# Six buffers for the experts' weights, the output in pieces, and other orders at the edges of scan, convolution and Performer

**Profile.** The page is one execution under the profiler, slowest core; times in us unless marked ns, Lnnn a source line. Parts: engine busy times, 40 slices in busy tenths (PEclk is TensorE's granted clock), DMA queues, the critical chain, the costliest instruction groups (busy, mean ns, idle before and its releaser), DMA issues. The chain is left out here.

```text
span 10739.2 us, 163898 instructions
## 1 busy us (share of the span) xinstructions
PE 9045.1 (84%) x58878; PEld 4711.9 (44%) x58878; DVE 7542.2 (70%) x8522; ACT 6059.0 (56%) x12480; POOL 5837.1 (54%) x3881
## 2 busy tenths in 40 slices
PE   7888888988888777577688889989898998799987
PEld 3333333333333333466655555555555554433334
DVE  5999999999999998566566665555666564344442
ACT  4666667666676665111166666666666666333333
POOL 5888889888988887566433333322332331024441
PEclk8999999999999999788798999999999999899998
DMA  2222222222222222666500000000000000300004
GB/s 71 77 78 74 80 80 79 77 80 79 80 77 79 77 78 75 187 197 199 162 1 1 5 2 5 5 1 5 1 5 1 5 2 10 138 1 1 1 1 145
DMA packets 259098, 623.58 MB, mean 58 GB/s; under 512 B 26279, under 2 KB 114447, under 8 KB 255992
## 3 DMA queue, kind: packets, MB, share of 16 engines
q1 hardware_dynamic: 203672, 438.27, 12.5%
q0 software_dynamic: 51840, 169.91, 5.4%
q10 hardware_dynamic: 2784, 4.92, 0.1%
HBM read 572.09 MB, written 40.90 MB: 57 GB/s over the span
## 5 line engine op out<-in xcount | busy, mean ns | idle before, releaser
L978 POOL TENSOR_TENSOR a_dBu<-a_du,a_Bs 128x960 f32<-128x960 f32 (+1 forms) x1280 | 2714.6, 2144 | 222.0 <-DVE a_H L750 202.0
L750 DVE TENSOR_TENSOR_SCAN a_H<-a_pA,a_dBu 128x962 f32<-128x962 f32 (+1 forms) x1280 | 2654.7, 2074 | 107.6 <-ACT a_pA L919 56.4
L919 ACT ACTIVATE a_pA<-a_delta,a_al 128x480 f32<-128x480 f32 (+1 forms) x2560 | 1624.8, 639 | 1148.0 <-DVE a_H L750 1143.1
L541 PE MATMUL a_pY<-a_H,cst 128*128 128x480 f32 (+1 forms) x5120 | 2211.7, 553 | 34.4 <-ACT a_Y L936 34.1
L758 DVE TENSOR_TENSOR a_H<-a_H,a_pC 128x960 f32<-128x960 f32 (+1 forms) x1280 | 1396.1, 1091 | 81.4 <-PE a_pC L541 80.2
L541 PEld LDWEIGHTS a_pY<-a_H,cst 128*128 128x128 f32 x5120 | 975.1, 193 | 704.5 <-issue 538.5
L3433 POOL TENSOR_TENSOR e_P<-e_P 128x1024 f32<-128x1024 f32 (+1 forms) x240 | 454.5, 1918 | 958.3 <-ACT e_P L3404 953.8
L541 PE MATMUL a_pC<-a_stk,a_sel 96*128 96x480 bf16 (+1 forms) x1280 | 471.0, 368 | 514.6 <-DVE a_H L758 505.9
L1089 POOL DMA_INDIRECT b_gath<-b_tab,b_idx x648 | 613.2, 946 | 382.5 <-issue 175.8
L2459 POOL TENSOR_TENSOR c_KF<-c_KF,c_dg 128x1056 f32<-128x1056 f32 x192 | 386.0, 2011 | 673.5 <-DVE c_MX L2219 673.0
L3305 DVE TENSOR_REDUCE e_part<-e_slot 128x2 f32<-128x1024 f32 (+3 forms) x400 | 418.6, 1069 | 428.4 <-PE e_slot L3154 426.6
(11 more groups left out here) (481 smaller groups left out, 17678.6 us busy)
## 6 DMA issues: line engine op xcount, KB each, us to landing
a_Bs<-a_brows SPq DMA_DIRECT2D x512, 480.0 KB
a_Bs<-a_brows SPq DMA_DIRECT2D x128, 384.0 KB
d_W<-in_d_w SPq DMA_DIRECT2D x32, 1024.0 KB, 8.0
f_W<-in_f_w SPq DMA_DIRECT2D x32, 1024.0 KB, 7.7
b_tab<-b_TT SPq DMA_DIRECT2D x32, 576.0 KB
b_gath<-b_tab,b_idx POOLq DMA_INDIRECT x648
a_zt<-a_sz SPq DMA_DIRECT2D x36, 256.0 KB
a_sz<-a_zt SPq DMA_DIRECT2D x16, 480.0 KB
```

The source lines that it names most:

```text
L541: return pe.matmul(out, lhsT, rhs, start=start, stop=stop, skip_group_check=True)
L750: v.tensor_tensor_scan(span(H[:, g % NH, :], g), factors(g), span(dBu[:, g % ND, :], g), 0.0, ALU.mult, ALU.add).then_inc(S(kind), 1)
L919: s.activation(pA[:, k, at:at + z], delta[:, u % 2, h, 0:z], ACT.Exp, scale=al[:, o + 2 * d, h, n:n + 1]).then_inc(S(kind), 1)
L978: g.tensor_tensor(inner(dBu[:, i % ND, :], i), du[:, u % 2, :, 0:z], Bs[:, p % NB, i % 2, 0:z].unsqueeze(1).broadcast_to([128, 2, z]), ALU ...
```

**Old kernel.**

| phase | from, us | length, us | PE busy | DVE busy | ACT busy | POOL busy | PEclk | DMA share |
|---|---|---|---|---|---|---|---|---|
| a | 0 | 4288 | 3565.84 | 3978.66 | 2820.00 | 3646.94 | 0.99 | 0.24 |
| b | 4288 | 1034 | 685.55 | 637.97 | 183.75 | 613.25 | 0.80 | 0.65 |
| c | 5322 | 3858 | 3451.46 | 2263.80 | 2489.84 | 1122.41 | 0.94 | 0.02 |
| d | 9180 | 207 | 152.28 | 74.98 | 65.37 | 0.00 | 0.87 | 0.47 |
| e | 9387 | 1138 | 1036.60 | 511.87 | 434.82 | 454.46 | 0.95 | 0.01 |
| f and output | 10525 | 214 | 153.33 | 74.97 | 65.25 | 0.00 | 0.85 | 0.51 |

**Task.**

```python
probs = softmax(einsum('bsd,ed->bse', x, gate_w) + gate_b, axis=1)
vals, idx = top_k(probs.transpose(0, 2, 1), 8)            # 8 tokens per expert and image
pooled = einsum('bked,bke->bed', gathered, topv)          # one row of 128 per expert and image
h = gelu(einsum('ebd,edh->ebh', [pooled, 1], weight1))    # weight1: 64 x 129 x 512
out = einsum('ebh,eho->ebo', [h, 1], weight2)             # weight2: 64 x 513 x 128
outputs[b, idx] += out * topv                             # back to the chosen tokens
```

**Modification.** Five places change.

1. *End of a.* `back` leaves out the last three pieces of the last image. They are put behind the scan by `last_pieces`, which weaves the steps of one piece between those of the next; they may use the PSUM banks of the scan, which is over.

```diff
@@ -319,7 +319,7 @@
...
     def back(b):
-        for c in range(9):
+        for c in range(9 if b < B - 1 else 6):
             k = 9 * b + c
@@ -368,6 +368,32 @@
...
+    def last_pieces(k):
+        yield from one_by_one(centre(k), var(k), centre(k + 1), norm_out(k), var(k + 1), project(k), centre(k + 2),
+                              norm_out(k + 1), add_in(k), var(k + 2), project(k + 1), norm_out(k + 2), add_in(k + 1),
+                              project(k + 2), add_in(k + 2))
+
     def piece_of(k):
         return k % 9 if k // 9 < B - 1 else 8 - k % 9
@@ -471,6 +501,8 @@
...
+    banks.extend([((("hc", G),), 5)] + [((("scan", G),), k) for k in (2, 3, 4)])
+    drain(free_of_crowd(last_pieces(9 * B - 3)))
 
@@ -1027,7 +1059,7 @@
...
     first = pieces(0)
-    for piece in [first[12]] + first[0:6] + first[13:16] + first[6:12] + first[16:]:
+    for piece in first[0:2] + [first[12]] + first[2:6] + first[13:19] + first[6:12] + first[19:]:
         ph.put(*piece)
@@ -1061,24 +1097,29 @@
...
         def _(sy):
...
-                sy.dma_start(tv[b][48, :, 2:4, :].rearrange("x q c -> x (q c)"), zero[:, :]).then_inc(S("edge"), 16)
+
+            def edges(b):
+                sy.dma_start(tv[b][0, :, 0:2, :].rearrange("x q c -> x (q c)"), zero[:, :]).then_inc(S(f"edge{b}"), 16)
+                sy.dma_start(tv[b][48, :, 2:4, :].rearrange("x q c -> x (q c)"), zero[:, :]).then_inc(S(f"edge{b}"), 16)
                 for dst in (tv[b][1:49, 0, 0, :], tv[b][0:48, 0, 2, :], tv[b][1:49, 48, 1, :], tv[b][0:48, 48, 3, :]):
-                    sy.dma_start(dst, zero[0:48, 0:128]).then_inc(S("edge"), 16)
+                    sy.dma_start(dst, zero[0:48, 0:128]).then_inc(S(f"edge{b}"), 16)
+
+            edges(0)
             for b in range(B):
...
                     sy.wait_ge(S("rows_out"), 12 * b + 6 * part + 6)
-                    for dy in range(2):
+                    for dy in range(2 if b or not part else 1):
                         for dx in range(2):
-                            sy.dma_start(tv[b][1 - dy + y.start:1 - dy + y.stop, 1 - dx:49 - dx, 2 * dy + dx, :]
-                                         .rearrange("y x c -> x y c"), TT[:, y, :]).then_inc(S("table"), 16)
+                            store_rows(sy, b, y, dy, dx)
+                if b == 0:
+                    for later in range(1, B):
+                        edges(later)
...
         @block.gpsimd
         def _(g):
-            g.wait_ge(S("edge"), 16 * 6 * B)
             for b in range(B):
+                g.wait_ge(S(f"edge{b}"), 16 * 6)
                 g.wait_ge(S("index"), b + 1)
@@ -1093,7 +1134,6 @@
...
         def _(pe):
-            pe.wait_ge(S("load"), 80)
@@ -1106,6 +1146,7 @@
...
                     if r == 0 and t_end == 2:
+                        pe.wait_ge(S("load"), 80)
@@ -1211,6 +1247,12 @@
...
                     v.tensor_tensor(idx[:, bb, :], w[4], w[3], ALU.add).then_inc(S("index"), 1)
+                    if b == 0:
+                        v.wait_ge(S("bn_root"), 1)
+                        chained(v.reciprocal(bn[:, 0:1], bn[:, 0:1]))
@@ -1241,9 +1283,6 @@
...
                 s.dma_start(dst, src).then_inc(S("load"), 16)
-            s.wait_ge(S("load"), 80)
-            s.activation(bn[:, 0:1], col[:, 3:4], ACT.Sqrt, bias=K["eps5"]).then_inc(S("bn_root"), 1)
@@ -1253,6 +1292,10 @@
...
+                    if u == 11:
+                        s.wait_ge(S("rows_out"), 12)
+                        for dx in range(2):
+                            store_rows(s, 0, slice(24, 48), 1, dx)
@@ -1267,12 +1310,17 @@
...
                         s.wait_ge(S("offset_turned"), b)
+                    if b == 0 and r == 0:
...
+                    if b == 0:
+                        s.activation(bn[:, 0:1], col[:, 3:4], ACT.Sqrt, bias=K["eps5"]).then_inc(S("bn_root"), 1)
+                        s.preload_act_table_set(TABLE)
@@ -1886,6 +1934,7 @@
...
         def _(sy):
             sy.dma_start(W[:, 0, :], A["c_W"][0]).then_inc(S("weights0"), 16)
+            sy.wait_ge(S("load"), 32)
@@ -2137,9 +2188,7 @@
...
             v.tensor_copy(identh[:, :], ident).then_inc(S("made"), 1)
-            v.wait_ge(S("later"), 32)
-            v.tensor_copy(pick[:, :], sel).then_inc(S("made"), 1)
-            v.wait_ge(S("made"), 7)
@@ -2260,6 +2309,9 @@
...
                     n, c = key
+                    if n == 0 and upto(kind, n, c) == 1:
+                        v.wait_ge(S("later"), 32)
@@ -2310,9 +2362,8 @@
...
             s.dma_start(kon[:, :, :], A["c_kon"]).then_inc(S("later"), 16)
+            s.wait_ge(S("load"), 32)
             s.dma_start(sincos[:, :, :], A["c_sc"]).then_inc(S("sincos"), 16)
-            s.preload_act_table_set(TABLE)
-            s.wait_ge(S("load"), 32)
             for kind, key in ph.order:
@@ -2484,10 +2535,10 @@
...
 
-def experts(nc, A, X, K, name):
...
     ph = Phase(nc, name)
     S = ph.sem
-    E, GE, NB = 64, 4, 4
+    E, GE, NB = 64, 4, 6
@@ -2501,8 +2552,13 @@
...
     PT = LG[:, :, :].rearrange("p r (t n) -> p r t n", n=128)
-    W1 = ph.sb("W1", [128, NB, GE, 512])
-    W2 = ph.sb("W2", [128, NB, GE, 4, 128])
+    W1 = ph.sb("W1", [128, NB - 2, GE, 512])
+    W2 = ph.sb("W2", [128, NB - 2, GE, 4, 128])
+    spare = XT[:, :, :].rearrange("p (r t) n -> p r (t n)", r=2)
+    w1 = [W1[:, i, :, :] for i in range(NB - 2)] + [spare[:, r, 0:2048].rearrange("p (e h) -> p e h", e=GE)
+                                                    for r in range(2)]
+    w2 = [W2[:, i, :, :, :].rearrange("p e j o -> p e (j o)") for i in range(NB - 2)] + [
@@ -2557,6 +2613,10 @@
...
         ph.put("spread", q)
+    pieces = []
+    for pr, c0, c1 in ((0, 0, 3), (0, 3, 6), (1, 0, 3), (1, 3, 5), (1, 5, 6)):
+        for b2 in range(2):
@@ -2569,10 +2629,17 @@
...
                     sy.wait_ge(S("down"), n - NB + 1)
+                elif n >= NB - 2:
+                    sy.wait_ge(S("pool"), n - NB + 3)
                 es = slice(n * GE, (n + 1) * GE)
-                sy.dma_start(W1[:, i, :, :], w1d[es, 0:128, :].rearrange("e p h -> p e h")).then_inc(S(f"w{i}"), 16)
-                sy.dma_start(W2[:, i, :, :, :].rearrange("p e j o -> p e (j o)"),
+                sy.dma_start(w1[i], w1d[es, 0:128, :].rearrange("e p h -> p e h")).then_inc(S(f"w{i}"), 16)
+                sy.dma_start(w2[i],
                              w2d[es, 0:512, :].rearrange("e (p j) o -> p e (j o)", j=4)).then_inc(S(f"w{i}"), 16)
+            if out is not None:
+                for b, a, z, q in pieces[0::2]:
+                    sy.wait_ge(S("residual"), q + 1)
+                    sy.dma_start(out[b, :, a:a + z], X[:, b * L + a:b * L + a + z]).then_inc(stored, 16)
+                sy.wait_ge(stored, 16 * len(pieces))
 
         @block.tensor
@@ -2825,6 +2892,10 @@
...
                     s.activation(H[:, n % 2, :, :, 0:B], H[:, n % 2, :, :, 0:B], ACT.Gelu).then_inc(S("gelu"), 1)
+            if out is not None:
+                for b, a, z, q in pieces[1::2]:
+                    s.wait_ge(S("residual"), q + 1)
+                    s.dma_start(out[b, :, a:a + z], X[:, b * L + a:b * L + a + z]).then_inc(stored, 16)
@@ -3469,13 +3540,8 @@
...
                 phase(nc, A, X, K)
-        with nc.Block() as block:
-
-            @block.sync
-            def _(sy):
-                for b in range(B):
-                    sy.dma_start(out[b], X[:, b * L:(b + 1) * L]).then_inc(stored, 16)
-                sy.wait_ge(stored, 16 * B)
+        if "f" in only:
+            experts3(nc, A, X, K, out, stored)
```

More of the change, by code:

```diff
@@ L369, in proj, with centre, var, norm_out @@
             ph.put("du", u, h)
+    def centre(k):
+        yield from take("b_centre", k)
+    def var(k):
+        yield from take("b_var", k)
+        ph.put("b_rstd", k)
+        give(("b_var", (k,)), ("b_ln", k + 1))
+    def norm_out(k):
+        ph.put("b_norm", k)
+        give(("b_centre", (k,)), ("b_norm", k + 1))
+        yield from ()
+    def project(k):
+        yield from take("b_out", k)
+    def add_in(k):
+        ph.put("b_res", k)
+        give(("b_out", (k,)), ("b_res", k + 1))
+        yield from ()
+    def last_pieces(k):
+        yield from one_by_one(centre(k), var(k), centre(k + 1), norm_out(k), var(k + 1), project(k), centre(k + 2),
+                              norm_out(k + 1), add_in(k), var(k + 2), project(k + 1), norm_out(k + 2), add_in(k + 1),
+                              project(k + 2), add_in(k + 2))
     def piece_of(k):
@@ L382, in drain, with free_of_crowd @@
             crowded[0] = False
+    def free_of_crowd(target):
+        crowded[0] = False
+        yield from target
     def first_maps():
@@ L1053, in wait_ring, with store_rows @@
             eng.wait_ge(S(before + "_out"), upto(before, *its))
+    def store_rows(eng, b, y, dy, dx):
+        eng.dma_start(tv[b][1 - dy + y.start:1 - dy + y.stop, 1 - dx:49 - dx, 2 * dy + dx, :]
+                      .rearrange("y x c -> x y c"), TT[:, y, :]).then_inc(S("table"), 16)
```

(15 more changed lines are left out.)

23 lines of the change are left out of this document (11 added, 12 removed).

**Effect.** The kernel now needs 0.57% less time.

The changed kernel took 10673.06 us (median of 4 runs, 10666.24 to 10688.25), the kernel before 10742.74 (4 runs, 10729.38 to 10753.02): a ratio of 0.9943, interval 0.9931 to 0.9955, so faster by some 60 us (48 to 74). The forecast was 10679, from 10650 to 10706. Its profiled execution took 10669.73 us, span 10667.9.

What follows compares the result with a forecast made beforehand. It took phase edges and the weight loops of d and f, where loads bound, as what matters. Weights -42, output -7.5, end of a -2.5, starts of b and c -5 each: -62 from 10741.0, so 10679 us, between 10668 and 10692 (wider 10650 to 10706).

Steps and rivals of the forecast that it cites:

- Weights (-42): Loops of d and f: loads on their way keep the queue full, 5.47 us per group, -21 us in each phase.
- The pace of the weights stays: Rival for d and f: 6.4 us per group remains, only two early groups count, -26 for -42, 10695 us; chance 0.13.
- the bound of 358 GB/s: Rival for the weight loads: HBM holds them at 358 GB/s, 8 us less gain, 10687 us; chance 0.06.
- Output (-7.5): End of f: ten output pieces start during the residuals instead of four transfers after them, -7.5 us, ends -6 and -10.
- End of a (-2.5): Last pieces of a: 5.6 us apart for 7.81, less 2 us lost at the first; -2.5 us, ends -5 and +1.
- Start of b (-5): Opening of b: rows 0 and 1 skip the load wait, stores and first gather come sooner; -5 us, ends -8 and 0.
- so the row of stores has no gap and the table is 6 us sooner: Start of b: four stores last until 4314, rows 6 to 11 are out about then, and the table gains 6 us.
- the other bound: Start of b: the first gather needs the index as well as the table; index estimated 3 to 5 us sooner.
- Start of c (-5): Start of c: PE starts 9.7 us sooner on fewer first loads, then waits for W[1]; -5 us, ends -9.7 and 0.
- Net -4.8: Start of c: PE's start 9.7 us sooner, less a 4.9 us wait for W[1]; taken as -5.
- both rivals: DVE's 48.32 us stall opening b: shorter, 10631 to 10655 us, chance 0.06; or returning with each image, 10824, chance 0.04.

Runs made afterwards that it cites:

- e4: The changed kernel with five weight buffers instead of six; one run, phase d 188.6 us and phase f 192.1 us.
- e7: The changed kernel with all ten output pieces on SP's queue; one run, 16.57 us from first residual to end of span, for 16.65.
- e5: The changed kernel, SP waiting for image 0's table before zeroing the edges of images 1 to 3; first gather 44.9 us behind the opening of b.
- e6: The changed kernel with W[1] issued behind the first of c's four copies, not the fourth; PE's wait for X 44.0 us behind c's opening, for 48.5.
- e10: The changed kernel with c's loads all issued at once as before, late cast of pick kept; PE's wait for X 43.8 us behind c's opening, for 48.5.
- e1: The kernel before with only the six weight buffers in d and f; 10713.26 us for 10755.21, ratio 0.9967.
- e2: The kernel before with only the output in ten pieces on two queues; 10743.89 us for 10755.21, ratio 0.9989.
- e3: The kernel before with only the changes at the edges of a, b and c; 10745.75 us for 10755.21, ratio 0.9992.
- e12: The changed kernel measured once more on another chip; 10682.29 us for 10762.75 before, ratio 0.992.
- e11: The changed kernel, later edges behind image 0's table, POOL held two tiles ahead for six tiles, then three; 10677.94 us for 10762.75 before, ratio 0.9918.
- e9: The changed kernel with POOL held three tiles ahead in b instead of five; one run, b 1027.5 us, for 1049.3 with five.
- e8: The changed kernel with POOL held two tiles ahead in b instead of five; one run, b 1026.5 us, for 1049.3 with five.

**Why the prediction was right, and where it was not.**

**Weights (-42): right, -45.** The term's reason stood as put: with two groups on their way the queue ran thin, and with more it gives a group every 5.44 us (5.47 forecast). d gave 3 us more than f. e4 shows that one buffer more would have brought nearly all of the pace. "The pace of the weights stays" is refuted: nine groups of 2.097 MB came in 5.44 us each, 385 GB/s. So for this one core is the bound of 358 GB/s that the Trainium skill gives ("DMA: Bandwidth & Descriptors", Where 436 GB/s comes from).

**Output (-7.5): right, -8.7, or -8.2 alone.** The start of the first piece and the rate carried the sum; e7 shows the second queue to be worth nothing.

**End of a (-2.5): the chain as forecast, its gain not seen in the phase.** From the scan's last step to the last residual it was 26.2 us for 28.6; over the other profiles 26.1 to 26.9 with the new end and 28.6 to 30.2 with the old. The scan's own end lay 2.6 us later in this profile, and over all profiles it scatters by more than 10 us, so the opening of b did not move.

**Start of b (-5): mis-sized, -0.8 in length, some -1.5 to the first gather.** The step that failed is "so the row of stores has no gap and the table is 6 us sooner". The stores did begin 4.6 us sooner (4298.55), but the last four, two on SP and two on ACT, went out at 4315.55, 2.2 us later than before, after rows 6 to 11, which now stand behind both offsets; and from 4316.69 the edges of images 1 to 3, which I had put behind the stores, ran among them. e5 gives back some 2 us by letting them wait. The index, which I took for the other bound, was as forecast (-4.5) and had slack.

**Start of c (-5): mis-sized, -1.6.** PE's start and W[1]'s landing were met. What failed is "Net -4.8": the sum took a wait for its own length only, and left out the half clock behind it. It also put all of the wait at W[1] (4.9 us): 1.65 stood there, because DVE and PE had already stood 3.12 and 2.59 us for the first copy of X, which was in no sum. e6, without the wait for W[1], gives -6.1 and e10, without either, -6.4.

**c as a whole (-17.6): not in the forecast, and its cause stays open.** c's code behind its start is the same. Its length follows the time that PE spends at the half clock, taken from the records of the granted clock:

| kernels | half clock in c, us | length of c, us |
|---|---|---|
| before, e1, e2 (old start of c) | 437 to 447 | 3856.5 to 3860.4 |
| after, e3, e4, e5, e7, e12 (new start) | 399 to 406 | 3839.4 to 3846.4 |
| e10 (new start, loads at once) | 413 | 3844.1 |
| e11 (new start, b as in e11) | 420 | 3846.8 |
| e6 (new start, W[1] early) | 434 | 3853.6 |
| e9, e8 (new start, gathers held in b) | 434, 451 | 3852.8, 3861.6 |

Forty us less at the half clock are some 16 us. The lengths fall into one group with the old start and, in six of six, another with the changed one; but e8, whose c is the changed one to the last instruction, is as slow as the kernel before, and so the start of c does not settle it. In the timed runs the edges together are worth 9 us (e3), not 17. That length and half clock go together is shown; what decides which of the falls of the clock c meets, and whether they make the difference or follow from it, is not. Without c's surplus of 12.6 us over its term the profile would have come to -58.7, against the -62 of the forecast: the overshoot of c and of d covered what the edges did not give. That the total came so near is in part luck.

**The bounds.** The ends of the five parts add up to -31 and -79, 10662 to 10710, and not to the "10668 and 10692" of the forecast. The result lies inside either.

**The stall at the start of b.** It did neither shrink nor return with each image (48.9 us, once): both rivals fell. e8 and e9 show what its length follows.

**What to carry to other kernels.**

When transfers bound a loop, compare the pace in the loop with the rate of a full queue elsewhere in the same trace: if it is lower, count the transfers on their way, and add buffers until the queue's own issue begins to wait; one buffer more may do. Price a short wait on PE by the matmuls behind it at the lower clock too: here 4.5 us hung on a wait of 1.65. Where one engine fills the DMA queue far ahead, look for others whose stalls grow with its run-ahead, and compare the end of the work they wait for with the moment they go on.

**What was not expected of the hardware.**

- The longer POOL ran ahead with indirect gathers, the longer ACT, PE and DVE stood: 9.0, 22.0 and 48.9 us of waiting on DVE for 18, 27 and 45 gathers ahead, with PE's signal 11, 24 and 47 us behind the end of its work.
- c's length moved between 3839 and 3862 us with 399 to 451 us of half clock for instructions that differ at its start alone.
- Small edge transfers behind big stores took 4.47 and 3.27 us each to issue (4316.69, 4321.21), for 0.29 when the queue was empty (4289.31), and delayed the stores that were still on their way by some 2 us (e5).
